# Turns and residual as rounded products, the values' weights read behind the first shift, and the shift as last product of a half

## The edit

- The maxima are turned by a product of rounded float32 (`negp` and a rounded identity `ident_r`, both F32R) in place of a transpose in float32. The maxima of VectorE are written rounded; GpSimd rounds the identity and the start of `negp` (`negp_in`).
- The residual `xb` is split by GpSimd into a rounded high and a rounded low part, and each is added by one product of 256 columns; before, it was one float32 product of 128 columns for each of two token tiles.
- The absolute maximum of the values' weights moves in VectorE's list from before the first keys' low part to behind the first shift; the product of the bound, the scales and both parts of value tile 0 move back accordingly, the low part to behind the second pair's first maxima.
- In the first half of each pair the product that adds the shift comes last instead of first, and TensorE waits for the shift only there.

The core of the diff (left out: declarations of the new tensors and semaphores, and the names of the tensor that is cleared and gets the mask):

```diff
@@ -310,6 +313,11 @@
                         ins = split_product(ps[:, st_bank("v", n), :], ((high, wvh[:, part]), (high, wvl[:, part]), (low, wvh[:, part])))
                     ins.then_inc(s["v_out"], 1)
 
+                def value_bound():
+                    pe.wait_ge(s["zb_made"], 1)
+                    pe.wait_ge(s["w_top_made"], 1)
+                    pe.matmul(ps[:, BOUND, 0:1], zb_wide[:], w_top[:], start=True, stop=True).then_inc(s["bound_out"], 1)
+
                 def score_maxima(j, t):
                     u = j % SLOTS
                     bank = SC
...
@@ -336,36 +344,39 @@
 
                 def turn_maxima(j):
                     if j == 0:
-                        pe.wait_ge(s["negp_in"], 16)
+                        pe.wait_ge(s["negp_set"], 1)
+                        pe.wait_ge(s["ident_rounded"], 1)
                     pe.wait_ge(s["max_made"], 2 * j + 2)
-                    pe.transpose(ps[:, SC, 0:P], negp[:], ident[:]).then_inc(s["max_turned"], 1)
+                    pe.matmul(ps[:, SC, 0:P], negp[:], ident_r[:], start=True, stop=True).then_inc(s["max_turned"], 1)
 
                 def shifted(j, c):
                     u = j % SLOTS
                     if c == 0:
                         pe.wait_ge(s["k2_made"], j + 1)
                         pe.wait_ge(s["q2_made"], j + 1)
-                        pe.wait_ge(s["shift_made"], j + 1)
                     for h in A_B:
                         wait_st_bank(pe, "s", 4 * j + 2 * c + h)
                     once = c == 0
-                    if once:
-                        for h in A_B:
-                            pe.matmul(ps[:, st_bank("s", 4 * j + h), :], fixed[HEAD[h], OTHER_KEYS],
-                                      shift[j % 2][HEAD[h], :].unsqueeze(1).to_broadcast([HD, 2, OWN_TOKENS]), start=True, stop=False)
                     for t in range(2):
                         kt = 2 * c + t
                         for n, (w, m) in enumerate([(k1, q1), (k2, q1), (k1, q2)]):
                             for h in A_B:
                                 bank = st_bank("s", 4 * j + 2 * c + h)
                                 ins = pe.matmul(ps[:, bank, t * OWN_TOKENS:(t + 1) * OWN_TOKENS], w[HEAD[h], u, tile(kt)],
-                                                m[HEAD[h], u, :], start=not once and n == 0, stop=once and t == 1 and n == 2)
+                                                m[HEAD[h], u, :], start=n == 0 and not (once and t), stop=False,
+                                                skip_group_check=once)
                         for h in A_B:
                             bank = st_bank("s", 4 * j + 2 * c + h)
                             if not once:
                                 ins = pe.matmul(ps[:, bank, t * OWN_TOKENS:(t + 1) * OWN_TOKENS],
                                                 fixed[HEAD[h], LAST_KEYS if kt == KT - 1 else OTHER_KEYS], shift[j % 2][HEAD[h], :],
                                                 start=False, stop=True)
+                    if once:
+                        pe.wait_ge(s["shift_made"], j + 1)
+                        for h in A_B:
+                            ins = pe.matmul(ps[:, st_bank("s", 4 * j + h), :], fixed[HEAD[h], OTHER_KEYS],
+                                            shift[j % 2][HEAD[h], :].unsqueeze(1).to_broadcast([HD, 2, OWN_TOKENS]), start=False,
+                                            stop=True, skip_group_check=True)
                     ins.then_inc(s["st_out"], 1)
 
                 def values(j, c):
...
@@ -446,9 +457,6 @@
                 warm_up(KEY_PRODUCTS)
                 score_maxima(0, 0)
                 score_maxima(0, 1)
-                pe.wait_ge(s["zb_made"], 1)
-                pe.wait_ge(s["w_top_made"], 1)
-                pe.matmul(ps[:, BOUND, 0:1], zb_wide[:], w_top[:], start=True, stop=True).then_inc(s["bound_out"], 1)
                 value_tile(0)
                 whole_queries(1)
                 whole_keys(1)
...
@@ -457,6 +465,8 @@
                 for i in STEPS:
                     if is_pair(i):
                         shifted(i, 0)
+                    if i == 0:
+                        value_bound()
                     if is_pair(i + 1):
                         score_maxima(i + 1, 0)
                     if i == 0:
...
@@ -500,9 +510,10 @@
                         values(i - 1, 1)
                 turn_att(PAIRS - 1)
                 project((PAIRS - 3,))
-                pe.wait_ge(s["xb_made"], 1)
-                for t in range(QT):
-                    pe.matmul(ps[:, KB, tile(t)], ident[:], xb[:, t, :], start=False, stop=False, skip_group_check=True)
+                for ready, part in (("xb_hi_made", xb_hi), ("xb_lo_made", xb_lo)):
+                    pe.wait_ge(s[ready], 1)
+                    pe.matmul(ps[:, KB, 0:QT * D], ident_r[:], part[:].rearrange("p t d -> p (t d)"), start=False, stop=False,
+                              skip_group_check=True)
                 project((PAIRS - 2, PAIRS - 1)).then_inc(s["h_out"], 1)
 
                 keep_warm(NORM_PRODUCTS)
...
@@ -673,7 +684,6 @@
                 act.activation(wvh[:, 1], wv[:, 512:AHD], ACT.Copy).then_inc(s["wvh_made"], 1)
                 queries_in(1)
                 keys_in(1)
-                values_hi(0)
                 act.activation(wvh[:, 0], wv[:, 0:512], ACT.Copy).then_inc(s["wvh_made"], 1)
 
                 for i in STEPS:
...
@@ -681,6 +691,7 @@
                         exp(i, 0, 0)
                         exp(i, 0, 1)
                     if i == 0:
+                        values_hi(0)
                         values_hi(1)
                     if is_pair(i):
                         phi_part(i, 0)
...
@@ -757,6 +768,10 @@
                         pool.tensor_tensor(wqkl[:, n, first:end], wqk[:, n, first:end], wqkh[:, n, first:end].bitcast(F32),
                                            ALU.subtract).then_inc(s[lo_made], 1)
 
+                pool.wait_ge(s["ident_in"], 16)
+                pool.tensor_copy(ident_r[:], ident[:]).then_inc(s["ident_rounded"], 1)
+                pool.wait_ge(s["negp_in"], 16)
+                pool.tensor_copy(negp[:], negp_in[:]).then_inc(s["negp_set"], 1)
                 pool.wait_ge(s["z_made"], 2)
                 for w, hi, lo, hi_made, lo_made in ((zk, zkh, zkl, "zkh_made", "zkl_made"), (zq, zqh, zql, "zqh_made", "zql_made")):
                     pool.wait_ge(s[hi_made], 1)
...
@@ -801,6 +816,10 @@
                         weights_lo(1, (j - 1,))
                     if 3 <= j <= 5:
                         residual_base(j - 3)
+                pool.wait_ge(s["xb_made"], 1)
+                pool.tensor_copy(xb_hi[:], xb[:]).then_inc(s["xb_hi_made"], 1)
+                pool.wait_ge(s["xb_hi_made"], 1)
+                pool.tensor_tensor(xb_lo[:], xb[:], xb_hi[:].bitcast(F32), ALU.subtract).then_inc(s["xb_lo_made"], 1)
 
                 def root(k):
                     pool.wait_ge(asked[k], 1)
...
@@ -932,16 +951,15 @@
                     dve.tensor_reduce(low_size[:, g:g + 1], halves[:, :, 0], AX, ALU.max).then_inc(s["low_sized"], 1)
 
                 queries_lo(0)
-                dve.wait_ge(s["wv_in"], 16)
-                dve.tensor_reduce(w_top[:], wv[:], AX, ALU.max, apply_absolute_value=True).then_inc(s["w_top_made"], 1)
                 keys_lo(0)
                 maxima(0, 0)
                 maxima(0, 1)
+                queries_lo(1)
+                shift_rows(0)
+                dve.wait_ge(s["wv_in"], 16)
+                dve.tensor_reduce(w_top[:], wv[:], AX, ALU.max, apply_absolute_value=True).then_inc(s["w_top_made"], 1)
+                keys_lo(1)
                 value_scales()
-                shift_rows(0)
-                queries_lo(1)
-                keys_lo(1)
-                values_lo(0)
 
                 for i in STEPS:
                     if i >= 2:
...
@@ -949,6 +967,8 @@
                             values_lo(n)
                     if is_pair(i + 1):
                         maxima(i + 1, 0)
+                    if i == 0:
+                        values_lo(0)
                     if i == 1:
                         values_lo(3)
                     if is_pair(i + 1) and i:
```

More of the change, by code:

```diff
@@ L114, in build @@
         ident = tensor("ident", [P, P])
+        ident_r = tensor("ident_r", [P, P], F32R)
         vec = tensor("vec", [P, VCOLS])
@@ L119, in build @@
         picks = tensor("picks", [P, QT])
-        negp = tensor("negp", [P, P])
+        negp_in = tensor("negp_in", [P, P])
+        negp = tensor("negp", [P, P], F32R)
         w0 = tensor("w0", [P, 2, WHOLE * P])
@@ L135, in build @@
         z = tensor("z", [P, KT, D])
+        xb_hi, xb_lo = (tensor(f"xb_{n}", [P, QT, D], F32R) for n in ("hi", "lo"))
         xb = tensor("xb", [P, QT, D])
@@ L173, in build @@
         trv, tr = ({k: tensor(f"{n}_{k}", [P, QT]) for k in NORMS} for n in ("trv", "tr"))
-        names = ("w0_in vec_in ident_in rows_in fixed_in_s picks_in negp_in wv_in wo_in mlp_in "
```

(11 more changed lines are left out.)

## The program it belongs to

```python
def _forward(x, ...):                        # x is already normalised once
    q = heads(_ln(x, lnq_s, lnq_b) @ Wq + bq)    # (4, 16, 512, 64)
    k = heads(_ln(x, lnk_s, lnk_b) @ Wk + bk)
    v = heads(_ln(x, lnv_s, lnv_b) @ Wv + bv)
    scores = einsum('bhqd,bhkd->bhqk', q, k) / sqrt(128)
    mask = triu(full((Sq, Sq), -999.0), k=Sq - 1)
    p = softmax(scores + mask)
    h = (p @ v) @ Wo + bo + x
    y = _ln(h, lnm_s, lnm_b)
    return gelu(y @ W1 + b1) @ W2 + b2 + h
...
x = x + layernorm(attention_block(layernorm(x)))
x = x + layernorm(gated_mlp(layernorm(x)))
```

## Baseline

| what | before |
|---|---|
| median of 3 runs | 103.83 us |
| the profiled execution: its own time | 104.3 us |
| its span on the slowest core (eight cores: 100.9 to 102.4) | 102.4 us |
| granted TensorE clock, eight cores | 0.979 to 0.993 |
| TensorE busy | 92.0 us, 90% of the span |
| VectorE busy | 78.2 us, 76% |
| ScalarE busy | 65.6 us, 64% |
| GpSimd busy | 52.1 us, 51% |

### Profiler output for the unedited kernel

One profiled execution on the slowest core, in us unless ns is written; L12 is line 12 of the kernel. 1 busy time (PEld: TensorE's weight loads), 2 busy tenths in 40 slices (PEclk: granted clock), 3 DMA queues, 4 the chain that ended last, 5 costly groups with the idle time before them and its releaser, 6 DMA issues.

```text
span 102.4 us, 2561 instructions; the slowest of 8 cores (100.9 to 102.4 us)
## 1 busy us (share of the span) xinstructions
PE 92.0 (90%) x987; PEld 71.6 (70%) x987; DVE 78.2 (76%) x169; ACT 65.6 (64%) x110; POOL 52.1 (51%) x61
## 2 busy tenths in 40 slices
PE   4989859999988999999999999999999998999900
PEld 1364525886866898887979987999566467899700
DVE  1767989788966998998989969582598746865862
ACT  0548775989796798978898893997038019464200
POOL 4350899457939839879398793000200312533520
PEclk9999999999999999999999999999999999999997
DMA  1977349999799940000000000000000000000001
GB/s 58 147 235 193 126 144 291 228 270 251 77 398 417 406 176 6 0 0 0 6 0 0 10 0 0 6 0 6 0 0 0 0 0 0 3 6 0 0 6 51
DMA packets 3637, 9.01 MB, mean 88 GB/s; under 512 B 670, under 2 KB 2216, under 8 KB 3624
## 3 DMA queue, kind: packets, MB, share of 16 engines
q1 hardware_dynamic: 3024, 8.65, 29.4%
q10 hardware_dynamic: 600, 0.17, 0.7%
HBM read 5.81 MB, written 0.13 MB: 58 GB/s over the span
## 4 chain that ended last, share of the span: by engine, by line
PE 65%; DVE 13%; DMA 8%; issue 6%; ACT 2%; POOL 1%; SPq 1%; POOLq 1%; DVEq 0%
PE ps L265 12%; PE ps L361 11%; DMA wv<-in_wv 8%; PE ps L535 5%; PE ps L388 5%; PE ps L328 4%; PE ps L427 4%; PE ps L390 4%; PE ps L391 4%; DVE negp L878 3%; PE ps L411 3%; PE ps L354 3%; PE ps L401 2%; DVE p L1053 2%; PE ps L366 2%
## 5 line engine op out<-in xcount | busy, mean ns | idle before, releaser
L792 POOL TENSOR_TENSOR plo<-p,phi 128x512 f16<-128x512 f32 x26 | 29.7, 1166 | 10.8 <-ACT phi L635 10.8
L878 DVE TENSOR_REDUCE negp<-ps 128x2 f32<-128x1024 f32 x16 | 19.5, 1224 | 4.9 <-PE ps L328 2.8
L626 ACT ACTIVATE p<-ps 128x512 f32<-128x512 f32 x32 | 17.3, 595 | 6.3 <-PE ps L361 3.8
L635 ACT ACTIVATE phi<-p 128x1024 f16<-128x1024 f32 (+1 forms) x17 | 17.1, 1011 | 0.8
L361 PE MATMUL ps<-q,k 64*128 64x256 f32 x192 | 15.4, 282 | 0.1
L361 PEld LDWEIGHTS ps<-q,k 64*128 64x128 f32 x192 | 14.2, 186 | 1.1 <-ACT p L626 0.3
L388 PE MATMUL ps<-val,phi 128*128 128x65 f16 x128 | 13.3, 193 | 0.0
L390 PE MATMUL ps<-val,phi 128*128 128x64 f16 x128 | 13.2, 194 | 0.0
L391 PE MATMUL ps<-val,plo 128*128 128x65 f16 x128 | 13.2, 192 | 0.0
L388 PEld LDWEIGHTS ps<-val,phi 128*128 128x128 f16 x128 | 11.7, 96 | 1.1 <-issue 0.3
L390 PEld LDWEIGHTS ps<-val,phi 128*128 128x128 f16 x128 | 11.8, 97 | 0.1
(11 more groups left out here) (158 smaller groups left out, 211.7 us busy)
## 6 DMA issues: line engine op xcount, KB each, us to landing
wf<-in_wf SPq DMA_DIRECT2D x3, 768.0 KB, 8.8
wfr<-wf SPq DMA_DIRECT2D x3, 768.0 KB, 14.1
wv<-in_wv SPq DMA_DIRECT2D x1, 512.0 KB, 7.8
wf<-in_wf SPq DMA_DIRECT2D x1, 512.0 KB, 12.4
wo<-in_wo SPq DMA_DIRECT2D x1, 512.0 KB, 15.3
wfr<-wf SPq DMA_DIRECT2D x1, 512.0 KB, 12.7
wqk<-in_wk SPq DMA_DIRECT2D x2, 192.0 KB, 8.0
wqk<-in_wq SPq DMA_DIRECT2D x2, 192.0 KB, 7.9
```

The lines of the kernel that those rows point to most:

```text
L626: act.activation(p32[:, c, h, :], ps[:, st_bank("s", n), :], ACT.Exp, scale=1.0 / ROOT)\
L635: act.activation(phi[j % 2][:, c, h, :], p32[:, c, h, :], ACT.Copy).then_inc(s["phi_made"], 1)
L792: pool.tensor_tensor(plo[j % 2][:, c, h, :], p32[:, c, h, :], phi[j % 2][:, c, h, :], ALU.subtract)\
L878: dve.tensor_reduce(negp[:].rearrange("p (h w) -> p h w", h=2)[:, :, t], ps[:, bank:bank + 2, :], AX, ALU.max, negate=True).then_inc(s["ma ...
```

## On the chip

Slower: a run takes 3.0% more time than it did.

The changed kernel took 107.06 us (median of 5 runs, 106.92 to 107.48) against 103.80 us (103.52 to 104.31). The ratio is 1.0297 with a 95% interval of 1.0263 to 1.0331: slower by 3.1 us, outside the predicted range.

The account below looks back on a forecast made before the run. The prediction took a chain through VectorE to bound the start, up to the second pair's maxima, and TensorE after it. Order 1.1, less residual 0.2 and turns 0.1, gave about 0.8 us more: 104.6 us, range 103.4 to 105.3.

Parts of the forecast that it names:

- The order: At the start, low part of value tile 0 behind the second pair's first maxima: second maxima product 1.0 to 1.2 us later.
- its 0.9 to 1.1 us lie open: Value tile 1 gets a free bank only after tile 0's low part ends near 18.2, so its time is exposed.
- is full from there on: TensorE from the second maxima product on, at 19.1 to 19.3 instead of 18.13; the delay was expected to stay.
- The wait for the shift: At the start, first shift about 0.8 us sooner; TensorE's wait of 0.7 us for it goes.
- the first exponential: At the start, it begins nearly 2 us sooner, but nobody behind waits for it.
- The way to the other side: Pair 0's earlier exponential and high parts make up tile 1's delay within the first two pairs; only gains stay, 103.3 us.
- The residual: In the chain ending at the first norm, four passes of 0.45 us become two of the same length: 0.22 us less.
- The turns: Eight turns of maxima: 0.1 us less.

## Afterwards

### Why the prediction was wrong

The change made the kernel slower by 3.1 us (103.80 to 107.06 us), and the forecast was 104.6 us, in the right direction and with a quarter of the loss. The main cause is the reordering at the start. By moving the maximum of the values' weights, and with it the low part of value tile 0, behind other work of VectorE, it leaves TensorE idle for 0.7 and 2.0 us within a few microseconds; and around the end of this idle time the granted clock of TensorE fell to half, 1.2 instead of 2.4 GHz, for 6.8 us on five cores and 3.4 us on the other three, over work that was dense. The kernel before with this reordering alone took 107.69 us, ratio 1.0344; the changed kernel with the reordering alone undone took 103.46 us, ratio 0.9958.

The loss splits into three terms. They add up to 3.1 us by construction, and by the intervals of the ratios each is uncertain by 0.3 to 0.5 us (an estimate):

- The half clock: 2.4 us. With the changed order kept, the gaps filled by products that nobody reads and the program held at its old length, the granted clock stayed at 1.00 and the kernel took 104.67 us. That is 1.0297 - 1.0069 = 0.0228 of 103.8 us. The cores agree: from the first scores product to the first norm TensorE took 61.7 us with the gaps filled (62.1 on one core that waited 0.4 us more for the first maxima), 63.2 us on the three cores of the changed kernel with 3.4 us at half clock, and 64.0 to 64.9 us on the five with 6.8 us.
- The order by itself: 1.15 us, from the same run and the one with the reordering undone (1.0069 - 0.9958 = 0.0111). It is value tile 1, laid open behind the low part of tile 0.
- Rounded turns, rounded residual and the shift as last product: 0.44 us gained, from the run with the reordering undone (1 - 0.9958).

Point by point:

- The order. The forecast had VectorE's list bound the start, the low part of tile 0 end behind the second pair's first maxima, and TensorE wait for it before value tile 1. That is what the trace shows, with a wait of 2.0 us on every core. It put the cost at 1.0 to 1.2 us, and 1.15 us was measured; how far that was luck is said in the last point. The wait of 0.7 us for the maximum of the values' weights, which the bound's product now has, was not named.
- The step that failed: the forecast said that of value tile 1 "its 0.9 to 1.1 us lie open", and took everything behind it to be as long as before, as TensorE "is full from there on". Those lengths were taken from rows at full clock, so the cost of a lower clock stood in the sum as nothing, without a reason. It measured 2.4 us. On core 2 tile 1 took 2.08 us, the scores product behind it 0.79 instead of 0.50, and the clock was back at 1.00 only near 25 us. The forecast counted the idle time as a wait and didn't ask what it does to the granted clock. The kernel before held a warning: TensorE's list starts with 12 products of ones before any data, and more products that nobody reads stand in the places where it would wait for the norms. The Trainium skill, page "TensorE: Matmul & The Clock Gate", section "What's actually happening", says that the slow clock is the default and that activity releases it; the granted clock of this case agrees, 1.00 from 10 to 75 us with the gaps filled and down to 0.50 where they were left open.
- The wait for the shift. It went, as forecast, and the first exponential came sooner, by 1.2 us on core 2, counted from the first scores product, and not by nearly 2 (15.33 - 10.70 against 16.88 - 11.04). It bought nothing: ScalarE then waited 3.4 us for value tile 1. The way to the other side that was named, that this head start makes up the delay, didn't come about.
- The residual: a gain of 0.22 us was forecast, and the products took 0.24 instead of 0.45 us in the chain, 0.21 us less. Right.
- The turns: a gain of 0.1 us was forecast for eight. In the chain five of them stand with 0.06 us where the float32 transposes stood with 0.11; the first and the last two are as long as before (0.31, 0.17 and 0.30 against 0.31, 0.16 and 0.29 us). That is 0.25 us, and with the residual 0.46 us, in agreement with the 0.44 us that the three parts gave together, where 0.3 was forecast.
- Not forecast: VectorE's first maxima now also wait until GpSimd has rounded `negp`, behind a small transfer. On core 1 TensorE waited 1.0 us for it (the rounding ran only at 11.81 us there); on the other seven it was no wait. The clock of core 1 fell at 16.7 us already, ahead of the wait of 2.0 us, so there the waits of 1.0 and 0.7 us came before the fall. Core 1 and core 2, without the wait, had the same span, 105.4 us, and the kernel with the reordering alone undone, which still rounds `negp`, took 103.46 us; so it isn't what made the kernel slower.
- The base was one core. On core 0 of the kernel before, whose rows carried the sum, VectorE waited 0.9 us for the values' weights to arrive and TensorE 0.8 us for their maximum, and TensorE took 8.4 us from its first scores product to the second pair's second maxima product (9.74 to 18.13 us). Six of the eight cores took 7.4 us and had no such wait of TensorE. With the changed order and the gaps filled this stretch took 9.1 us, also on core 0. So the order cost 1.7 us at that point against the six, and only 0.7 against core 0. That the forecast of 1.1 us lay between the two, at the measured 1.15 us, was luck.

The range, 103.4 to 105.3 us, was the range of the order and the gains alone. Its upper end had no room for TensorE at half clock.

### What to carry to other kernels

Where a reordering opens idle time on TensorE, count it twice: as the wait, and as a possible fall of the granted clock over the dense work that follows, which here cost twice as much as the order itself (2.4 against 1.15 us). Short waits alone need not do it: the kernel before had waits of TensorE of 0.7 to 0.8 us in this stretch, and the one with the reordering undone a wait of 0.9 us, at a clock of 1.00. Before an operation is moved back on the engine that bounds a stretch, follow what hangs on it through the order of buffers (here maximum, scale, low part, free bank, next tile), and put it behind only what has slack. And an experiment that adds instructions must be held at the old program length, or its end may come late for a reason of its own.

### What the runs showed that was not expected

- Two gaps of 0.7 and 2.0 us, with 0.8 us between them in which TensorE did the bound's product and the second pair's first scores products, brought 6.8 us at half clock, which began 0.4 us before the second gap ended (core 2). From the first scores product on, no gap was longer than 2.0 us on any core. With the gaps filled by 3 and 8 products of 128x512, the clock stayed at 1.00 on all cores in that stretch. With the reordering alone on the kernel before, the gap of 2.0 us was the only new one, and the clock fell for 6.8 us on five cores and 3.4 us on three as well. Which part the shorter gap has is open.
- Eleven more products, 22 instructions, brought a tenth packet of 16 KB in the queue of instructions, and the last output tile landed after 2.8 to 4.3 us instead of 1.6. Eleven products taken out of a branch that never runs brought this back, from 106.83 to 104.67 us. That the length of the program does it is shown; that the packet's transfer gets in the way of the output's is argued from the two standing in the same microsecond of the profile.
- A rounded product of 128 columns stands in the chain with 0.06 us, a float32 transpose of the same tile with 0.11, in five of the eight turns.
